# Column sums of the quantised ctx chunks: four products over a running sum, or sixteen straight from the chunk

**Profiler page.** How to read it: one execution, slowest core, us unless ns; L and a number is a source line. 1 busy time by engine, 2 the same in 40 slices (tenths; PEclk the granted TensorE clock), 3 DMA queues, 4 the chain that set the end, 5 groups by cost and what they waited for, 6 DMA issues and landing times.

```text
span 1056.8 us, 11253 instructions
## 1 busy us (share of the span) xinstructions
PE 939.6 (89%) x4192; PEld 416.0 (39%) x4192; DVE 666.1 (63%) x1006; ACT 360.4 (34%) x281; POOL 295.3 (28%) x256
## 2 busy tenths in 40 slices
PE   1689886799696778899999999999959989999998
PEld 1333332344242333344444444444424434444443
DVE  5469374657396777666777777777566694444443
ACT  4735456456445652222222333333226520000000
POOL 2226655364356021333333323223420000000000
PEclk9799988899897888899999999999989989999999
DMA  9665797976848803231333333333349630994112
GB/s 356 240 268 199 245 368 227 350 271 204 289 165 274 282 21 78 79 71 54 89 90 90 90 90 90 90 90 90 80 125 336 255 110 1 314 347 136 80 80 79
DMA packets 131686, 179.52 MB, mean 170 GB/s; under 512 B 111024, under 2 KB 111024, under 8 KB 113968
## 3 DMA queue, kind: packets, MB, share of 16 engines
q1 hardware_dynamic: 126848, 144.72, 43.8%
q10 hardware_dynamic: 4752, 34.08, 8.1%
q0 software_dynamic: 32, 0.00, 0.1%
HBM read 113.77 MB, written 37.75 MB: 143 GB/s over the span
## 4 chain that ended last, share of the span: by engine, by line
PE 58%; DVE 12%; issue 10%; DMA 8%; POOL 5%; ACT 5%; ACTq 0%; SPq 0%; DVEq 0%; POOLq 0%
PE ps L1099 36%; PE ps L1111 19%; DVE w_slots L849 5%; POOL x_tile L691 3%; PE ps L1079 3%; DMA ctx_stage<-in_ctx 2%; DVE small_operands L789 2%; DMA q1T<-x_q 2%; ACT x_i L462 1%; DMA w_raw<-in_w_gu 1%; DMA x_tile<-in_x 1%; DMA w_raw<-in_w_dn 1%; DVE ctx_u L762 1%; POOL ctx_slot L698 1%; DMA qT_odd<-q_f 1%
## 5 line engine op out<-in xcount | busy, mean ns | idle before, releaser
L1079 PE MATMUL ps<-ctx_slot,q1T 128*128 128x512 f16 x1024 | 237.2, 394 | 22.5 <-DMA q1T<-x_q 11.1
L1099 PE MATMUL ps<-w_slots,qT_even 128*128 128x512 f16 x1024 | 233.5, 391 | 21.1 <-issue 8.6
L1099 PE MATMUL ps<-w_slots,qT_odd 128*128 128x512 f16 x1024 | 231.9, 389 | 21.8 <-issue 19.7
L1111 PE MATMUL ps<-w_slots,qiT 128*128 128x512 f16 x1024 | 224.1, 382 | 4.1 <-DVE gate_and_up L891 4.1
L1079 PEld LDWEIGHTS ps<-ctx_slot,q1T 128*128 128x128 f16 x1024 | 102.7, 101 | 154.4 <-issue 16.8
L1099 PEld LDWEIGHTS ps<-w_slots,qT_even 128*128 128x128 f16 x1024 | 102.0, 100 | 151.8 <-issue 32.2
L1099 PEld LDWEIGHTS ps<-w_slots,qT_odd 128*128 128x128 f16 x1024 | 101.8, 100 | 151.2 <-issue 35.2
L1111 PEld LDWEIGHTS ps<-w_slots,qiT 128*128 128x128 f16 x1024 | 100.8, 99 | 127.3 <-DVE w_slots L849 4.6
L529 ACT ACTIVATE q_f<-q_i 128x2048 f16<-128x2048 int8 x32 | 61.1, 1910 | 195.0 <-DVE q_i L861 190.1
L920 DVE SCALAR_TENSOR_TENSOR down_tmp<-ps,small_operands,down_scales_b 128x512 f32<-128x512 f32 x64 | 48.0, 750 | 99.3 <-PE ps L1111 99.2
L870 DVE TENSOR_REDUCE small_operands<-x_and_xs 128x1 f32<-128x2048 f32 x19 | 43.4, 2284 | 105.9 <-POOL x_and_xs L672 102.3
(11 more groups left out here) (91 smaller groups left out, 679.1 us busy)
## 6 DMA issues: line engine op xcount, KB each, us to landing
ctx_stage<-in_ctx ACTq DMA_DIRECT2D x32, 1024.0 KB, 8.1
x_scratch<-x_tile SPq DMA_DIRECT2D x16, 1024.0 KB, 5.0
w_raw<-in_w_gu SPq DMA_DIRECT2D x16, 1024.0 KB, 9.1
x_tile<-x_scratch SPq DMA_DIRECT2D x16, 1024.0 KB, 8.4
x_tile<-in_x SPq DMA_DIRECT2D x15, 1024.0 KB, 9.4
x_and_xs<-x_scratch SPq DMA_DIRECT2D x15, 1024.0 KB, 5.8
out_x<-x_tile SPq DMA_DIRECT2D x15, 1024.0 KB, 5.1
w_raw<-in_w_dn SPq DMA_DIRECT2D x8, 1024.0 KB, 9.2
```

Of the source, the lines that this page charges most:

```text
L1079: last = nc.tensor.matmul(ps[:, bank(g), :], q1T[m][:, k, :], ctx_s[j % 4][:, k, :], start=(k == 0), stop=(k == KT - 1))
L1099: last = nc.tensor.matmul(ps[:, bank(S2 + i), :], qT[t % 2][:, which, k, :], wsl[:, unit(p, k // 4), hl, k % 4, :], start=(k == 0 and hl = ...
L1111: last = nc.tensor.matmul(ps[:, bank(S3 + i), :], qiT[t % 8][:, k, :], wsl[:, unit(4 + c, k // 4), hl, k % 4, :], start=(k == 0 and hl == ...
```

**Old kernel.**

- Median of 3 runs: 1054.46 us (1053.47 to 1055.18)
- The profiled execution: its own time: 1058.52 us
- its span, first to last instruction: 1056.8 us
- TensorE, busy share of the span: 89%
- VectorE: 63%
- ScalarE: 34%
- GpSimd: 28%
- Mean granted TensorE clock: 0.95
- Moved by DMA: 179.52 MB, 170 GB/s over the span

**Reference program.**

```python
x = x + xattn(layernorm(x), ctx_4096, ...)      # stage one
x = x + ffn(layernorm(x), w_gate, w_up, ...)    # stages two and three

def xattn(x1, x2, x1_scale, x1_zp, x2_scale, x2_zp):
    q1 = fake_quant(x1, x1_scale, x1_zp)
    q2 = fake_quant(x2, x2_scale, x2_zp)
    return matmul(q1, q2)

def fake_quant(x, scale, zp):
    q = clip(round(x / scale + zp), 0.0, 255.0)
    return (q - zp) * scale

def ffn(x, ...):          # quantised rows, quantised weights
    inter = silu(gate_out) * up_out
    return quant_gemm(quantise(clip(inter)), w_down)
```

**Change tried.** The running sum and its additions are gone. TensorE multiplies the ones by all sixteen pieces of the chunk itself, once the chunk's casts are done: 16 products a chunk for 4. The tables move the sums: of chunks 0 and 1 to g 4 and 8 (from 6 and 9), of 2 and 3 nowhere, of chunks 4 to 7 to g 28, 32, 36 and 40 (from 25, 29, 33 and 37). `col_bias` follows one g behind, as before.

```diff
-        acc = at("ctx_colacc", 194, [P, 4, CW], fp16)
...
-        adds_at = {4: (1,), 5: (2,), 6: (3,), 7: (5,), 8: (6,), 9: (7,), 10: (9, 10), 11: (11,), 12: (13,), 13: (14,), 14: (15,)}
-        adds_at.update({g + 1: (q,) for g, q in quad_at.items() if g >= 20})
...
-        colsum_after = {6: 0, 9: 1, 11: 2, 14: 3, 25: 4, 29: 5, 33: 6, 37: 7}
-        colbias_at = {7: 0, 10: 1, 12: 2, 15: 3, 26: 4, 30: 5, 34: 6, 38: 7}
+        colsum_after = {4: 0, 8: 1, 11: 2, 14: 3, 28: 4, 32: 5, 36: 6, 40: 7}
+        colbias_at = {5: 0, 9: 1, 12: 2, 15: 3, 29: 4, 33: 5, 37: 6, 41: 7}
...
-            def col_add(q):
...
-                for q in adds_at.get(g, ()):
-                    if q % 4:
-                        col_add(q)
...
             def col_sum(j):
-                pe.wait_ge(acc_ready, j + 1)
+                pe.wait_ge(c_cast, 3 * j + 3)
+                pe.wait_ge(c3_cast, j + 1)
                 if j:
                     pe.wait_ge(colbias_ready, j)
-                for q in range(4):
-                    last = nc.tensor.matmul(ps[:, 7, :], ones[:, :], acc[:, q, :], start=(q == 0), stop=(q == 3))
+                for k in range(KT):
+                    last = nc.tensor.matmul(ps[:, 7, :], ones[:, :], ctx_s[j % 4][:, k, :], start=(k == 0),
+                                            stop=(k == KT - 1))
                 last.then_inc(colsum_done, 1)
```

More of the change, by code:

```diff
@@ L130, in build @@
         c3_quant, c3_cast = sem("c3_quant"), sem("c3_cast")
-        acc_step, acc_ready, colsum_done, colbias_ready = sem("acc_step"), sem("acc_ready"), sem("colsum_done"), sem("colbias_ready")
+        colsum_done, colbias_ready = sem("colsum_done"), sem("colbias_ready")
         mv_ready, stats_ready, ln_ready = sem("mv_ready"), sem("stats_ready"), sem("ln_ready")
```

**After the run.** New time over old: 0.9891, so faster.

| | before | after |
|---|---|---|
| Median of 6 runs each | 1054.82 us (1051.09 to 1059.44) | 1045.16 us (1041.0 to 1047.37) |
| The profiled execution: its own time | 1058.52 us | 1046.30 us |
| its span | 1056.8 us | 1044.6 us |
| Mean granted TensorE clock | 0.95 | 0.963 |

The ratio is 0.9891, 95% interval 0.9868 to 0.9915: the change makes the kernel about 1.1% faster. By the medians that is 9.7 us, by the ratio 11.5, by the two profiled executions 12.2. Forecast were 13.4 us and 1041.0; 1045.16 lies inside the range of 1034 to 1050.

The account below looks back on a forecast made before the run. The prediction took VectorE's additions, which hold up the casts in stage one, as the bound. 31.0 us available less 2.4, 12.2 and 3 gave 13.4 us, so 1054.46 - 13.4 = 1041.0 us, range 1034 to 1050.

Parts of the forecast that it names:

- What bounds stage one, and that the additions hold the casts: Stage one: VectorE's additions delay the next quantisation, so ScalarE waits six times before casts, together 27.9 us.
- 31.0 - 2.4 - 12.2 - 3 = 13.4 us for the last cast: ScalarE, chunks 4 to 7: 31.0 us available, less load issues 2.4, landing waits 12.2, transposes 3; GpSimd's last cast 13.4 earlier.
- Waits for VectorE of 10 to 18 us: Profile sign: ScalarE's waits for VectorE in chunks 5 to 7 sum to 10 to 18 us instead of 27.9.
- those left are ended by a landing: Profile sign: ScalarE's remaining waits for VectorE in chunks 5 to 7 end when a load lands.
- The added products cost nothing: TensorE: twelve more products a chunk, 20.7 us in all, hidden by the wait for tile 15.
- 10.5 us of cover: TensorE before group 54: ready at 257.3 us, tile 15 at 267.8, leaving 10.5 us for added work.
- no wait in front of the sums over 1 us: Profile sign: TensorE's 128 sum products take 0.22 us each, with no wait above 1 us before them.
- The walk: TensorE's groups and sums added up from 53.20 us, reaching the end of group 53 and its sums at 257.3 us.
- Nothing of this chain between 214.5 and 281.2 is touched: From the end of GpSimd's last cast through weight loads, split and tile 15 to group 54: the change alters nothing.
- the rest moves as a block: After group 54: everything comes 13.4 us earlier together.
- TensorE as the bound: Rival: lower clock in the sums lengthens TensorE's path, deciding from 23.9 us growth; 1058.1 us, kernel slower; chance 0.06.
- The DMA engines as the bound: Rival: from 146 to 216 us transfers need 60.2 us, shrinking at most 9.8; time 1044.7 to 1050 us; chance 0.22.

Follow-up runs that it names:

- the repeat: The changed kernel measured once more in five rounds, nothing altered: 1045.96 us, ratio 0.9894 to the kernel before.
- the run with 13.8 us more: The changed kernel with 32 products instead of 16 in the sums of chunks 4 to 7, same result: 1057.94 us.
- the run with scaling and scalars earlier: The changed kernel with chunk 4's scaling at group 28 and GpSimd's scalars of tiles 9 and 11 before the cast of a chunk's last quad: 1069.23 us.

**Why the prediction was right, and where it was not.**

- **What bounds stage one, and that the additions hold the casts**: right. With the additions back all the gain is lost. One of the six waits was read too simply: the profile ends the 8.23 us in the earlier trace rows by "issue". ScalarE first waited for VectorE's quantisation, then issued two loads from 200.06 to 201.71 and only then cast.
- **31.0 - 2.4 - 12.2 - 3 = 13.4 us for the last cast**: 12.67 measured. The total was near, its terms were mixed; that their errors made up for each other is luck. The landings stayed shorter than the value chosen: median 7.0 us (4.8 to 12.8) where I took 9.2, and loads ended 2.2 us of ScalarE's waits and 2.0 of VectorE's, together 4.2 against 12.2. Transposes took 3.1 us of ScalarE's time, as counted (3). The difference went into what had no term: 3.8 us for GpSimd's scalars, 5.4 us that ScalarE still waits for VectorE. VectorE, for its part, waits 12.1 us for GpSimd's casts of the last quads: the quantisation of a chunk's second quad needs the uint8 buffer that such a cast frees (`quant_quad` waits for quad q - 2). So the loop has become shorter, but it is still closed. "Waits for VectorE of 10 to 18 us" was too much, and "those left are ended by a landing" was true of one of the three.
- **The added products cost nothing**: right for the amount that was added and these places; with four products in place of sixteen g54 and the time stay where they are. **But the reason given, 10.5 us of cover, was wrong**, and so was "no wait in front of the sums over 1 us". The walk gave TensorE 8 sums and no wait. It met one of 6.50 us, for a scaling of ScalarE which I had counted only as "nothing" for GpSimd; the sum of the next chunk waits for it as well. With the lower clock behind it (2.6 us) that is 9.1 us of the 10.5. Tile 15 came 2.4 us later than forecast (270.25 against 267.8), and so 3.88 us are left in front of g54.
- The deeper error in that step is that it compared two arrivals as if they were independent, TensorE at 257.3 and tile 15 at 267.8. Tile 15's chain runs through VectorE's evacuations, which wait for TensorE. 13.8 us more in front of group 44 cost 12.0 us, 3.46 us there cost 6.7, and 3.46 us behind group 53 cost nothing.
- **"Nothing of this chain between 214.5 and 281.2 is touched", and "the rest moves as a block"**: half right. From the last cast (12.67) to g54 (10.96) 1.7 us are lost. The weights' loads take longer: ScalarE starts on the second one at 217.07 instead of 227.89, 10.8 us earlier. Shorter waits for transposes give most of that back, and the split starts 12.3 us earlier (235.90 against 248.22). Then the split itself loses 0.8 us and tile 15's transpose 0.6 (7.39 against 6.79). Stage two starts 10.2 us earlier (313.76 against 323.99), little less than g54. The criterion that I had set for the block, 13 us in the cast and much less at g54, is met in kind, at a small size.
- **TensorE as the bound**: I gave it 0.06, with the clock as its only mechanism and a growth of 23.9 us as its price. The real knee is right behind the change, through the evacuation of group 43: TensorE's part is ready 0.2 us before it is needed (1.2 in the repeat), and the run with 13.8 us more is no faster than the kernel before (ratio 1.0016, 0.9994 to 1.0038).
- **The DMA engines as the bound**: in the change they don't set the time, since less to store doesn't change it with TensorE right behind, but they do hold part of the casts, 3.5 to 5.0 us. That the stretch of the earlier trace rows shrank from 70 to 56 us is no test of the 60.2 us that this rival allowed at the least, since it also moved 16.9 MB instead of 19.5. By the Trainium skill, "DMA: Bandwidth & Descriptors", Specifications, about 358 GB/s is one core's limit from HBM; from 202 to 216 us 422 GB/s were moved, which does not agree with it as a ceiling.

In all: 13.4 us forecast, 12.67 measured at the cast, 10.96 at g54, and 9.7 by the medians or 11.5 by the ratio at the end, on either side of what g54 shows.

**What to carry to other kernels.**

A wait in front of an instruction is cover only for work that the awaited chain doesn't itself depend on. Before you count it, follow that chain back: if it passes through an in-order stream that waits for the same engine (evacuations here), the cover is what lies behind the last such point, not the whole wait. Likewise, when the waits on a path go, list every semaphore of the instructions on it, also those that never waited before; the next one (the scaling of the previous sum, the scalars of a tile) is already there. And a chain given by the profile is an inference: where two arrivals are close, look at the waits of the engine on which they meet, and take work off one of them in a run.

**What the runs showed of the hardware.**

- The same transpose of 128 x 2048 fp16 (0.5 MB) took 4.2 us at best in the kernel before and 20.1 and 27.6 us in the run with scaling and scalars earlier; the ctx loads of 1 MB issued while these two were in flight took 17.4 to 25.5 us. From 161 to 175 us, within the first, the DMA engines had a busy share of 0.81 with 100 GB/s moved. I had expected no time over the 9.2 us of the earlier trace rows. What made them slow was not isolated.
- The Trainium skill, "Advanced Engine Details and Errata", X-Bar Transpose (TRN2), has transposes as fast as regular transfers. From issue to landing the runs don't show it: in the kernel before, the shortest transpose took 4.2 us for 0.5 MB, the shortest of the 16 stores took 3.8 us for 1 MB. These times are not split into a fixed part and a rate, so they give no bandwidth.
- A swap of a few scalar operations on GpSimd, 2.2 us of gain at its place, cost 26.8 us in the run with the two slow transposes. Where transfers of several queues meet, an earlier start is not always a gain.
